# Routing of a mixture of experts batch by batch, with a fixed region of rows per expert

### Which function is being tuned?

```python
x = x + ga * attention(layernorm(x) * (1 + ca) + sa)           # 16 heads of 8, not causal
h = layernorm(x) * (1 + cb) + sb
r = h + causal_attention(rmsnorm(h, g1), wq, wk, wv, wo)       # 16 query heads, 4 key heads of 64
xf = rmsnorm(r, g2)                                            # 4096 tokens x 128
logits = xf @ router_w + router_b                              # 8 experts
vals, idx = top_k(logits, 2); scores = softmax(vals)
oh = one_hot(idx, 8)                                           # 4096 x 2 x 8
pos = cumsum(cumsum(oh, axis=0), axis=1)                       # count over tokens, then over the two choices
emask = oh * (pos < 512)                                       # capacity: 4096 / 8
m = max over the two choices of (emask @ arange(8))            # one expert for each token
y = gelu((xf @ w2[m]) * (xf @ w1[m])) @ w3[m]                  # hidden width 256
slot = y where a choice is within the capacity, else xf
out = x + gb * (r + sum over the two choices of slot * scores)
```

### What does the change do?

The routing runs batch by batch. Expert e owns a fixed region of rows in DRAM: expert 0 has 4096 rows, every other expert 1024. A token's slot is then the region's first row plus a running count, and the counts that batches leave (`carry`, `base`) are all that one batch passes to the next. `tplace`, a second table beside `texp`, says for each of the 40 tiles which tile of the DRAM buffer it is; SyncE reads it into a register for each load of rows. The DRAM buffer grows from 40 to 96 tiles, and two transfers instead of one fill it with blanks early in the kernel. The squares, powers and scalings of the row norms of batches 0 to 2 move from behind the epilogue into causal rounds 13 to 15, on ScalarE, VectorE and GpSimd; batch 3's stand between the routing steps. The routing of batch 0 is put before the second part of the epilogue. `choose` takes one batch's logits to its top two, one-hot and row sums, `place` from there to its slots. GpSimd scatters each batch's eight tiles when its slots are there. In the expert loop ScalarE instead of VectorE copies the outputs out of PSUM, its loop is unrolled, and the 16 residual instructions of VectorE, which stood before the loop, follow every second tile. The buffers of outputs go from 16 to 12.

```diff
-YSLOTS = 16
+YSLOTS = 12
+PLACES = (NTOK + (E - 1) * 2 * CAP) // P
+BLANKS = ETILES - NTOK // P
 NORM_V = {
...
+          13: {15: ("rows", 0)}, 14: {15: ("rows", 1)}, 15: {15: ("rows", 2)}}
 NORM_A = {
...
+          13: {8: ("rows", 0)}, 14: {8: ("rows", 1)}, 15: {8: ("rows", 2)}}
 NORM_P = {
...
+          13: {19: ("rows", 0)}, 14: {19: ("rows", 1)}, 15: {19: ("rows", 2)}}
+ROWS_AT = {(13 + b, s): (b, s - 25) for b in range(3) for s in range(25, 33)}
-        rows_in = nc.dram_tensor("rows_in", [ETILES * P, DW], F32).ap()
+        rows_in = nc.dram_tensor("rows_in", [(PLACES + BLANKS) * P, DW], F32).ap()
@@ SyncE @@
             def load_rows(k, u):
-                sp.dma_start(exp_xs[:, k * DW:(k + 1) * DW], rows_in[bass.ds(u * P, P), :]).then_inc(tile_in[k], 16)
+                place = sp.value_load(tplace[0:1, bass.ds(u, 1)], min_val=0, max_val=PLACES + BLANKS - 1)
+                sp.dma_start(exp_xs[:, k * DW:(k + 1) * DW],
+                             rows_in.rearrange("(t p) d -> t p d", p=P)[bass.ds(place, 1)].rearrange("o p d -> (o p) d")
+                             ).then_inc(tile_in[k], 16)
@@ GpSimd @@
+            def row_power(b):
+                pool.wait_ge(rt_var, b + 1)
+                pool.tensor_tensor(st4[:, b, 1, :], st4[:, b, 0, :], epsb[:, 1, :], ALU.add).then_inc(rt_eps, 1)
+                pool.wait_ge(rt_eps, b + 1)
+                pool.tensor_tensor(rstd4[:, b, :], st4[:, b, 1, :], mhalf, ALU.pow).then_inc(rt_rstd, 1)
-            for k in range(2):
...
-                pool.tensor_tensor(rsq[k], src, src, ALU.mult).then_inc(rt_sq, 1)
-            pool.wait_ge(rt_var, 1)
-            for b in range(B):
-                pool.tensor_tensor(rstd4[:, b, :], st4[:, b, 1, :], mhalf, ALU.pow).then_inc(rt_rstd, 1)
-            pool.wait_ge(e_slot, 1)
             for t in range(NTT):
+                if t % NT == 0:
+                    pool.wait_ge(slot_in, t // NT + 1)
+                if t == NT // 2:
+                    row_power(B - 1)
                 pool.indirect_dma_start(rows_in, bass.IndirectOffsetOnAxis(slot[:, t:t + 1], 0), hff[:, t, :], None
                                         ).then_inc(scat, 16)
@@ ScalarE @@
+            def row_squares(b):
...
+                act.activation(late_sq[b], hres[:, b, :, :], ACT.Square, scale=ROOT).then_inc(rt_sq, 1)
+            def row_scaled(b, j):
...
+                act.activation(late_rows[b][:, j, :], hres[:, b, j, :], ACT.Copy, scale=rstd4[:, b, j:j + 1]
+                               ).then_inc(rt_scaled, 1)
+            turned_copy(0)
+            turned_copy(1)
+            row_squares(3)
+            for j in range(NT):
+                row_scaled(3, j)
+            turned_copy(2)
+            turned_copy(3)
-            with act.Fori(0, ROUNDS) as rr:
...
+            def outputs(t):
+                act.wait_ge(m_y, t + 1)
...
+                act.activation(m_yv[:, t % YSLOTS, :], psO[:, t % 2, 0:P], ACT.Copy).then_inc(m_yc, 1)
+            for t in range(ETILES):
+                act.wait_ge(m_u, t + 1)
+                act.activation(m_hv[:, t % 4, :], m_uv[:, t % 4, :], ACT.Gelu).then_inc(m_h, 1)
+                if t >= 3:
+                    outputs(t - 3)
@@ TensorE @@
+            turn_rows(0)
+            for i in range(4):
+                side(EPILOGUE, i, base, 0, NKV, flat(side_work(NKV - 1)))
+            logits(0)
+            turn_rows(1)
+            for i in range(4, len(EPILOGUE)):
+                side(EPILOGUE, i, base, 0, NKV, flat(side_work(NKV - 1)))
+            counts(0)
+            logits(1)
+            ranks(0)
+            turn_rows(2)
+            counts(1)
+            logits(2)
+            ranks(1)
+            counts(2)
+            turn_rows(3)
+            ranks(2)
+            logits(3)
+            counts(3)
+            ranks(3)
@@ VectorE @@
+            for b in range(3):
+                weighted_rows(b)
             for bank in (1, 0):
                 for part in range(2):
                     norm(NKV - 1, 1, G - 1, bank, part)
+            def choose(b):
...
+            def place(b):
...
+                vch(v.tensor_tensor(by_e, by_e, base[:, :].unsqueeze(2).to_broadcast([P, E, NT]), ALU.add))
+                v.tensor_tensor(base[:, :], base[:, :], upto[:, b, :].rearrange("p (e n) -> p e n", n=NT)[:, :, NT - 1], ALU.add)
...
+                v.tensor_copy(slot[:, n], slotf[:, n]).then_inc(slot_in, 1)
+            epilogue_reads(0, 4)
+            choose(0)
+            place(0)
+            epilogue_reads(4, len(EPILOGUE))
+            choose(1)
+            row_variance(3)
+            place(1)
+            choose(2)
+            weighted_rows(3)
+            place(2)
+            choose(3)
+            place(3)
...
+            v.tensor_tensor(tplace[:, :], skipped[0:1, :], tile_no[0:1, :], ALU.add).then_inc(e_slot, 1)
             for t in range(ETILES):
...
-                if t >= 3:
-                    outputs(t - 3)
+                if t % 2 == 0 and 2 <= t < 2 + 8 * B:
+                    residual(t // 2 - 1)
```

More of the change, by code:

```diff
@@ L295, in build @@
         pf = carve(RING * 512).rearrange("p (r n) -> p r n", r=RING)
-        wexp_all = carve(SLOTS * WE, True).rearrange("p (k n) -> p k n", k=SLOTS)
+        hf = carve(NTT * DW, True).rearrange("p (b j d) -> p b j d", b=B, j=NT)
+        hfT = carve(2 * S).rearrange("p (r n) -> p r n", r=2)
+        oh, cnt, em, ea = (carve(B * TOPK * NE).rearrange("p (b n) -> p b n", b=B) for _ in range(4))
+        lg, v8 = (carve(B * NE).rearrange("p (n e) -> p n e", e=E) for _ in range(2))
+        ix = carve(B * NE).bitcast(U32).rearrange("p (n e) -> p n e", e=E)
+        ixf, sc, tk, asg2 = (carve(TOPK * NTT).rearrange("p (n k) -> p n k", k=TOPK) for _ in range(4))
+        row_sum, start_c = (carve(B * 16).rearrange("p (b a) -> p b a", b=B) for _ in range(2))
+        upto, past_e = (carve(B * NE).rearrange("p (b n) -> p b n", b=B) for _ in range(2))
+        few = carve(E * 32).rearrange("p (e n) -> p e n", e=E)
+        past, pastd = (carve(ETILES * E).rearrange("p (t e) -> p t e", e=E) for _ in range(2))
+        segm, skipped = carve(TOPK * NE), carve(ETILES)
+        assert taken[0] <= 11 * S, taken[0]
+        carve(11 * S - taken[0])
+        wexp_all = carve(SLOTS * WE).rearrange("p (k n) -> p k n", k=SLOTS)
         exp_xs = carve(SLOTS * DW)
@@ L328, in build @@
         O16 = sb("O16", [P, 2, NT, D], F16)
+        late_rows = [tiles(O16[:, :, :, :].rearrange("p a j d -> p (a j d)").bitcast(F32))]
         xhl_late = O16[:, :, :, :].rearrange("p a j d -> p a (j d)")
@@ L331, in build @@
         n2s_late = sb("n2s_late", [P, NT, D])
+        late_rows += [n2s_late[:, :, :], sqh, late_rows[0]]
+        sqx = tiles(xs[:, 0, :, :].rearrange("p a n -> p (a n)").bitcast(F32))
+        late_sq = [sqh, sqh, sqx, sqx]
         ph0, pl0 = (probs16[:, k, :, :].rearrange("p (r a) n -> p r (a n)", a=2) for k in range(2))
@@ L350, in build @@
         sm1, sm2 = sb("sm1", [P, NTT]), sb("sm2", [P, NTT])
[L351 to L354, removed]
+        row_sum16 = sb("row_sum16", [P, B, 16], BF16)
+        carry = sb("carry", [P, 16])
+        ohm16 = sb("ohm16", [P, B, NE], BF16)
+        ntile, tend, base, first_place, to_next = (sb(n, [P, E]) for n in ("ntile", "tend", "base", "first_place", "to_next"))
         past7, slotf = sb("past7", [P, ETILES]), sb("slotf", [P, NTT])
@@ L660, in _ @@
                     pool.wait_ge(fill_ready, 1)
-                    pool.dma_start(rows_in.rearrange("(t p) d -> p t d", p=P), empty).then_inc(zero_in, 16)
+                    spread = rows_in.rearrange("(t p) d -> p t d", p=P)
+                    for t0 in range(0, PLACES + BLANKS, ETILES):
+                        n = min(ETILES, PLACES + BLANKS - t0)
+                        pool.dma_start(spread[:, t0:t0 + n, :], empty[:, 0:n, :]).then_inc(zero_in, 16)
                 if t == 7:
@@ L695, in _ @@
                 low_half(c, 0, 0)
+            def row_power(b):
[3 more added lines that the diff above has]
+                pool.tensor_tensor(rstd4[:, b, :], st4[:, b, 1, :], mhalf, ALU.pow).then_inc(rt_rstd, 1)
             def norm2(op, c, part=0):
-                if op == "power":
+                if op == "rows":
+                    row_power(c)
+                elif op == "power":
                     norm2_power(c, part)
@@ L795, in norm2_late @@
                 act.activation(n2s_late[:, j, :], hres[:, c, j, :], ACT.Copy, scale=rstd2[1][:, j:j + 1]).then_inc(n2_out, 1)
+            def row_squares(b):
+                if b == 0:
+                    act.wait_ge(xn_out, 16 * B)
+                if b == 2:
+                    act.wait_ge(projected, NKV - 1)
+                if b == 1 or b == 3:
+                    act.wait_ge(rt_var, b)
+                act.wait_ge(side_V, start(HKV * (b + 1) + 1, "V") if b + 1 < B else start(NKV, "V") + count(EPILOGUE, "V"))
```

(229 more changed lines are left out.)

75 lines of the change are left out of this document (18 added, 57 removed).

### What does the profiler show before the change?

The page is one execution under the profiler, slowest core; times in us unless marked ns, Lnnn a source line. Parts: engine busy times, 40 slices in busy tenths (PEclk is TensorE's granted clock), DMA queues, the critical chain, the costliest instruction groups (busy, mean ns, idle before and its releaser), DMA issues.

```text
span 1291.0 us, 35821 instructions
## 1 busy us (share of the span) xinstructions
PE 1102.7 (85%) x14728; PEld 824.7 (64%) x14728; DVE 1047.2 (81%) x2425; ACT 871.3 (67%) x1508; POOL 999.5 (77%) x795
## 2 busy tenths in 40 slices
PE   4879886799999999999999999999999995600991
PEld 2777774466776767767677676776776774600881
DVE  5677765889998899999989989899898875591675
ACT  3746572598888898888889888888888892100330
POOL 2655875599899988989999888898898994236454
PEclk8989997899999999999999999999999998555995
DMA  6250002331221211222122221222120200032793
GB/s 224 48 147 2 2 18 76 81 78 39 71 59 47 77 38 54 64 65 72 38 56 61 58 79 46 54 64 56 56 55 23 51 2 1 0 118 59 225 301 146
DMA packets 49247, 90.83 MB, mean 70 GB/s; under 512 B 8897, under 2 KB 19137, under 8 KB 48833
## 3 DMA queue, kind: packets, MB, share of 16 engines
q1 hardware_dynamic: 46128, 81.21, 22.1%
q0 software_dynamic: 2960, 7.38, 2.2%
HBM read 43.96 MB, written 13.01 MB: 44 GB/s over the span
## 4 chain that ended last, share of the span: by engine, by line
PE 55%; DVE 19%; POOL 13%; issue 4%; ACT 3%; SPq 3%; DMA 2%; POOLq 0%; DVEq 0%; ACTq 0%
PE psS L1207 7%; PE psS L1206 7%; POOL probs L714 5%; PE psS L1228 4%; PE psS L1229 4%; PE psS L1230 4%; PE psO L1132 4%; PE psO L1120 4%; PE psT L1132 3%; PE psT L1155 3%; POOL rows_in L742 2%; PE psT L1149 2%; PE psS L1210 2%; POOL probs L654 2%; PE psT L1120 2%
## 5 line engine op out<-in xcount | busy, mean ns | idle before, releaser
L714 POOL TENSOR_TENSOR probs<-arena,probs 128x512 f16<-128x512 f32 x576 | 655.2, 1161 | 76.1 <-ACT probs L912 73.7
L924 ACT ACTIVATE arena<-psS 128x512 f32<-128x512 f32 x576 | 338.1, 587 | 98.1 <-PE psS L1207 57.4
L912 ACT ACTIVATE probs<-arena 128x512 f16<-128x512 f32 x576 | 361.2, 627 | 15.0
L1228 PE MATMUL psS<-vb,probs 128*128 128x65 f16 x2304 | 302.4, 193 | 8.1 <-DVE arena L1653 3.8
L1229 PE MATMUL psS<-vb,probs 128*128 128x64 f16 x2304 | 303.7, 194 | 0.0
L1230 PE MATMUL psS<-vb,probs 128*128 128x65 f16 x2304 | 301.8, 192 | 0.0
L1228 PEld LDWEIGHTS psS<-vb,probs 128*128 128x128 f16 x2304 | 220.2, 97 | 72.3 <-issue 18.9
L1229 PEld LDWEIGHTS psS<-vb,probs 128*128 128x128 f16 x2304 | 215.3, 97 | 59.3
L1206 PE MATMUL psS<-arena 128*128 128x512 f16 (+3 forms) x768 | 250.0, 326 | 0.2
L1207 PE MATMUL psS<-arena 65*128 65x512 f16 (+3 forms) x768 | 245.8, 328 | 0.0
L1230 PEld LDWEIGHTS psS<-vb,probs 128*128 128x128 f16 x2304 | 216.7, 98 | 0.0
(11 more groups left out here) (271 smaller groups left out, 2735.2 us busy)
## 6 DMA issues: line engine op xcount, KB each, us to landing
arena<-arena SPq DMA_DIRECT2D x240, 128.0 KB, 2.4
arena<-w_exp_dram SPq DMA_DIRECT2D x40, 384.0 KB, 4.2
arena<-xnT_d SPq DMA_DIRECT2D x16, 512.0 KB, 3.4
wkv<-w_d SPq DMA_DIRECT2D x16, 352.0 KB, 4.2
rows_in<-arena POOLq DMA_DIRECT2D x1, 2580.0 KB, 20.5
arena<-rows_in SPq DMA_DIRECT2D x40, 64.5 KB, 3.3
arena<-x_dram SPq DMA_DIRECT2D x4, 512.0 KB, 5.2
hres<-x_dram SPq DMA_DIRECT2D x4, 512.0 KB, 4.8
```

The source lines that it names most:

```text
L714: pool.tensor_tensor(pl[:, r, :], pf[:, r, :], ph[:, r, :], ALU.subtract).then_inc(lo_P, 1)
L912: act.activation(ph[:, s % RING, :], pf[:, s % RING, :], ACT.Copy).then_inc(b_hi, 1)
L924: act.activation(pf[:, s % RING, :], score_banks[s % SCORES], ACT.Exp).then_inc(b_exp, 1)
L1228: pe.matmul(dst, high, vb[:, p, j, 0:OW], start=first, stop=False, skip_group_check=True)
```

### How long did it take before?

| what | value |
|---|---|
| median of three runs (lowest to highest) | 1293.07 us (1291.06 to 1294.33) |
| the profiled execution's own time | 1292.88 us |
| its span | 1291.0 us |
| mean granted TensorE clock | 0.928 of full speed |

### What did the forecast say?

The prediction saw a serial chain from attention to the first expert tile, then an expert loop paced by SyncE's issues: 1293 - 38 (chain broken) + 21 (register reads) + 3 (norms) = 1279 us, range 1258 to 1294.

### Faster or slower?

Change in run time: -1.2%.

The changed kernel takes 1277.87 us (1276.59 to 1279.11), the kernel before 1293.68 us in the same comparison. The ratio is 0.9881 with a 95% interval of 0.9864 to 0.9899, a gain of 1.2% or 15 us. The profiled executions have spans of 1277.3 and 1291.0 us, 13.7 us apart.

The account below looks back on a forecast made before the run.

Parts of the forecast that it names:

- The scatters: Between attention and first expert tile: scattering starts near 1097 us under later batches' routing, experts near 1153 instead of 1191; gain 38 us.
- Four small routings on VectorE: In the routing: routing four times costs VectorE four runs of small, nearly fixed-cost instructions; no separate size given.
- The single dates: Before the expert loop: first scatter near 1097 us, last slots at 1135, last scatter at 1147.
- Batch 1's stall: In the routing: batch 3's norm passes through ScalarE, GpSimd and TensorE in between, stalling batch 1; no size given.
- The read of each tile's place by SyncE: In the SyncE-paced expert loop: 0.6 us more for each of 32 refills plus 2 us at the start, 21 us lost.
- The rival of equal size: In the expert loop: VectorE's 16 moved residual instructions, 19 us in all, lengthen it; set up with the experiments, no chance given.
- VectorE's residual work: In the expert loop: the residual work fits into the loop slowed by the register reads; no cost added.
- The forecast's way to a slower time: Register read costs 1.1 us a refill, 36 us in all, rounds lose 6, time near 1297 us; slower given chance 0.12.
- Norms inside the three causal rounds ... cost about 3 us: In the causal rounds, with TensorE at 9 tenths and ScalarE at 8: the norms placed there cost about 3 us.

### Why was the prediction right in its sum, and where a step of it missed?

The main cause of the gain is that the 32 scatters of rows, 1.26 us each on GpSimd, run under the routing of later batches, because a fixed region per expert makes a batch's slots known before all tokens are counted. The main cause of the loss that eats more than half of it is one register read by SyncE for each load of rows in the expert loop. The forecast was 1279 us as a sum of -38, +21 and +3; the measured time is 1277.9 us.

**The scatters, forecast to gain 38 us: held.** From the last conversion of probabilities to the first expert tile it took 116.9 us before and 77.6 us after, 39.3 us less. With GpSimd held before its first scatter until the tables were ready, batch 3's power of the norm ahead of that wait, and everything else as changed, that stretch took 107.3 us and the kernel 1308.1 us in one run (1294.4 us for the kernel before beside it). So the overlap is worth 29.6 us. The other 10 us are a shorter routing: with the scatters held, the first scatter, which waits for the tables, starts 63.0 us after the last conversion, against 72.7 us in the kernel before. No run shows which part of the change made it shorter (norms ahead, the routing beside the epilogue). Four small routings on VectorE cost more than one, as forecast, but not at a nearly fixed cost each: an instruction on 128x64 elements took 0.22 us, one on 128x256 0.42 us. The single dates were forecast 3 to 6 us early, of which 3.1 us were lost ahead of this stretch: first scatter 1102.4 for 1097, last slots 1137.9 for 1135, last scatter landed 1153.0 for 1147. One part had no term in the forecast: the last scatter lands 4.7 us after its issue here, with the eight weight loads issued beside it, where it took 2.3 us in the kernel before and with the scatters held, the loads there being issued some 30 us ahead of it. That the loads slow it is argued from these traces; no run moved them.

**Batch 1's stall, forecast: seen.** VectorE (DVE) waits 6.9 us for batch 1's ranks, and GpSimd (POOL) 4.3 us for its slots, in the timeline of the changed kernel (in brackets the idle time before an instruction, and what ended it):

```profile
1109.41 0.23 DVE L1856 TENSOR_TENSOR ohm<-cst,expert 128x64 bf16<-128x64 f32 x1
1116.55 0.29 DVE L1860 TENSOR_TENSOR_SCAN arena<-arena,psS 128x64 f32<-128x64 f32 x1 [6.92 <-PE psS L1376]
```

```profile
1113.43 0.96 POOL L759 DMA_INDIRECT rows_in<-arena,slot  x1 [0.30 <-issue]
1118.73 0.96 POOL L759 DMA_INDIRECT rows_in<-arena,slot  x1 [4.34 <-DVE slot L1868]
```

TensorE's program puts batch 2's logits ahead of those ranks, and batch 2's logits wait for a copy on ScalarE that stands behind batch 3's norm. But the end pays little: when SyncE had issued its eight weight loads (8.6 us, which stand ahead of the rows as forecast), it waited only 2.0 us more for the last scatter. The other order was not tried.

**The read of each tile's place by SyncE, forecast to cost 21 us: held, though the numbers under it were off.** The loop went from 74.9 to 97.5 us, 22.5 more. With the experts' regions cut to the lengths that this input needs, so that SyncE reads no place, it took 75.1 us and the kernel 1258.2 us, a ratio to the kernel before of 0.9723 (0.9703 to 0.9742) against 0.9881. That is 0.0158 of 1294 us, or 20 us, for this one read. The rival of equal size, 16 residual instructions of VectorE at 1.21 us, fell: with them left out and the read kept, the loop took 97.7 us and the kernel 1280.6 us. So VectorE's residual work does fit into the slower loop, as forecast. TensorE's clock is no cause either: the clock granted over the loop is 0.96 of full speed before and after. Over 24 tiles of the rolled loop the mean spacing of row loads went from 1.86 to 2.52 us, in the unrolled last round from 1.48 to 2.19; so one read costs 0.66 to 0.71 us, but it is paid in the 28 spacings after the first 12 row loads rather than in 32 refills. The forecast took 0.6 us from issues of 1.0 to 1.2 us with such a read and 0.34 us without; their difference is 0.7 to 0.9 us, so that its 0.6 was not what its own figures give. The first 12 row loads took 14.0 us instead of 10.0, where 2 us more was forecast: back to back they repeat every 1.09 us, against 0.48 us without the read, but the kernel before then waits 3.4 us among them for TensorE and VectorE, the changed one 0.3 us. The errors nearly cancel, so the closeness of the 21 us is in part luck. The forecast's way to a slower time, a read of 1.1 us for each refill and 6 us lost in the rounds, is thus refuted. The Trainium skill, page "DMA: Bandwidth & Descriptors", section "Latency and other measured facts", gives a floor of about 600 ns for a `tensor_load`; the 0.66 to 0.71 us of one read in this trace agree.

**"Norms inside the three causal rounds ... cost about 3 us": this step failed,** although 3.1 us are indeed lost by the end of the rounds. Rounds 13 and 14 take 53.0 us each in both traces, with the norms and without: their cost is zero. In round 15 the changed kernel loses 1.2 us (42.3 us from its first conversion to its last, against 41.0; 42.2 us in the four other traces of the new order). No projections of a next round are left there, and the chain of waits alternates between ScalarE's exponentials and conversions. In the chain of the changed kernel there:

```profile
1059.00 0.50 ACT arena L961
1059.52 0.63 ACT probs L949
1060.16 0.49 ACT arena L961
1060.67 0.63 ACT probs L949
```

An exponential and a conversion repeat every 1.15 us. Where one of the eight scalings of rows, which the change moved here, stands between them, it is 1.29 us, in ScalarE's timeline:

```profile
1065.42 0.62 ACT L949 ACTIVATE probs<-arena 128x512 f16<-128x512 f32 x1
1065.94 0.58 ACT L961 ACTIVATE arena<-psS 128x512 f32<-128x512 f32 x1
1066.42 0.40 ACT L831 ACTIVATE arena<-hres,rstd 128x128 f32<-128x128 f32 x1
1066.71 0.62 ACT L949 ACTIVATE probs<-arena 128x512 f16<-128x512 f32 x1
```

Eight times 0.14 us is 1.1 us, nearly the whole loss; no run took the norms out of the rounds. The remaining 1.9 us are lost before 240 us, ahead of all causal rounds (0.6 to 2.5 us in the other four traces of the new order, 1.8 to 3.7 us with round 15): between the first and the tenth 1024-wide split of probabilities on GpSimd in the first attention 47.8 us pass before and 49.9 us after (50.1 to 50.6 us in the others). There stands the filling of the DRAM buffer with blanks, in the timeline of GpSimd, first before, then after:

```profile
54.44 2.19 POOL L661 DMA_DIRECT2D rows_in<-arena  x1
```

```profile
55.17 5.32 POOL L678 DMA_DIRECT2D rows_in<-arena  x3
```

For 96 tiles it takes three transfers (40, 40 and 16 tiles; the section on the change says two), and GpSimd is held 3.1 us longer by issuing them. That this is the cause is argued from the traces; no run took the fill away. The forecast had no term for it, so it is luck that its 3 us for the norms met the measured 3.1 us.

### What carries over to other kernels?

Making a result known piece by piece is worth as much as the transfers that it lets start early; hold those transfers alone in a run, and the rest of a large change shows what it is worth by itself. When a layout trades a computed address for one that has to be read, look at who issues the loads: in a loop paced by the issuing queue, each read is paid in full, here 20 us of a gain of 39. When two suspects have the same size, as the register reads and the moved vector work had here, take each away by itself. A total that comes out close does not confirm its terms: here 1.9 of 3.1 us were lost in another place than the forecast 3 us.

### What did the runs show that was not expected?

A copy of 128x32 elements on VectorE, which took 0.20 us in the kernel before, took 2.04 us in the changed one. There it starts at the end of the last causal round, while GpSimd still splits probabilities, and it ends with GpSimd's last split, at 1080.0 us. VectorE's copy in the timeline of the kernel before, then in that of the changed one, and GpSimd's run there:

```profile
1096.88 0.20 DVE L1729 COPY arena<-cst 128x32 f32<-128x32 f32 x1
```

```profile
1078.01 2.04 DVE L1800 COPY arena<-cst 128x32 f32<-128x32 f32 x1 [1.58 <-ACT arena L961]
```

```profile
1069.90 10.10 POOL L740 TENSOR_TENSOR probs<-arena,probs 128x512 f16<-128x512 f32 x9
```

All runs with this order show it: 2.04 to 2.07 us in the four other traces, each time ending with GpSimd's last split. The Trainium skill, page "SBUF — State Buffer", section "Who interferes with whom", says that a VectorE copy can take the port pair that it shares with GpSimd, and that whichever comes second waits for the whole instruction of the first; the trace agrees as to the wait, though this copy outlasted more than one split. The copy stands on the chain that ended last and delays the rows of batches 0 to 2 and the last round's output norm behind them; what it costs the end was not measured.
